# Placement arithmetic of the routed rows: from GpSimd to a prefix sum on VectorE

## The edit

POOL's 29 steps are cut to three. The gates' sum and reciprocal, the positions and the indices are made by DVE. Instead of a chain over four tiles, DVE takes one prefix sum (`tensor_tensor_scan`) over 8 experts x (start, 4 tile counts), in which a factor of zero in `r_keep` restarts the sum at each expert. `first_choice` and `second_choice` move to the head of slots 0 and 2, behind `low_q` and ahead of the first clip; the scan (`positions`) goes to the same place in slot 3, and the rest (`indices`) behind `low_k` of slot 3. POOL labels the rows in slot 2, behind its root, and in slot 3 does the last two gate operations and the scatters, behind its root. ACT copies counts and ranks apart and takes the exponential of the logits ahead of tile 5's instead of behind tile 7's. The first two passes land in a lead of four units at the front of each region, so nothing has to be thrown away; `sorted_rows` grows from 35072 to 44288 rows, of which the experts read as many as before.

```diff
+        self.LEAD = 2 * self.N // self.U
+        self.REG = self.B * self.N // self.U + 1 + self.LEAD
...
+    r_count, r_run = sb("r_count", [P, E, QT + 1]), sb("r_run", [P, E, QT + 1])
+    r_next, r_keep = r_count[:, :, 0], sb("r_keep", [P, E, QT + 1])
...
-        def route_scatter(b):
...
-            for t in range(QT):
-                then(b, pool.tensor_tensor(r_pos[:, t], r_rank[:, 0, t], r_next[:], ALU.add))
-                then(b, pool.tensor_tensor(r_next[:], r_rank[:, 1, t], r_next[:], ALU.add))
...
+        def label_rows(b):
+
             step[0] = 0
+            then(b, pool.tensor_scalar(xn_rows[:, :, D], xn_rows[:, :, D], float(N), None, ALU.add))
+            pool.wait_ge(s_rboth, b + 1)
+            pool.sem_inc(s_rpass, 1)
+            then(b, pool.tensor_scalar(xn_rows[:, :, D + 1], r_best[0], float(E), None, ALU.add))
+
+        def scatter_rows(b):
+            pool.wait_ge(s_rtot, b + 1)
+            then(b, pool.tensor_tensor(xn_rows[:, :, D + 2], r_less[:, :, E], r_rtot, ALU.mult))
+            pool.tensor_tensor(xn_rows[:, :, D + 3], r_rtot, xn_rows[:, :, D + 2], ALU.subtract).then_inc(s_rmeta, 1)
+            pool.wait_ge(s_rmeta, b + 1)
+            pool.sem_inc(s_rpass, 1)
+            pool.wait_ge(s_ridx, b + 1)
+            pool.sem_inc(s_rpass, 1)
             for t in range(QT):
...
+            if p == 2:
+                label_rows(b)
             if p == 3:
-                route_scatter(b)
+                scatter_rows(b)
...
             exps(4)
             evict("v")
+            if p == 2:
+                act.wait_ge(s_rmax, b + 1)
+                act.activation(r_less[:], r_less[:], ACT.Exp).then_inc(s_rexp, 1)
             exps(5)
...
+        def positions(b):
+
+            v.wait_ge(s_rrank, b + 1)
+            then(b, v.tensor_tensor_scan(r_run[:].rearrange("p e t -> p (e t)"), keep, r_count[:].rearrange("p e t -> p (e t)"), 0.0, ALU.mult, ALU.add))
+            v.tensor_copy(r_next, r_run[:, :, QT])
+            then(b, v.tensor_tensor(r_pos[:], r_rank[:], r_run[:, :, 0:QT].rearrange("p e t -> p t e"), ALU.add))
+
+        def indices(b):
+
+            then(b, v.tensor_tensor(r_sel_all[:], r_sel_all[:], r_pos[:].unsqueeze(1).broadcast_to((P, 2, QT, E)), ALU.mult))
+            then(b, v.tensor_reduce(r_posf, r_sel_all[:], AX.X, ALU.add))
+            v.tensor_copy(r_idx_all[:], r_posf).then_inc(s_ridx, 1)
+            v.wait_ge(s_rexp, b + 1)
+            then(b, v.tensor_reduce(r_tot, r_less[:, :, 0:E], AX.X, ALU.add))
+            v.reciprocal(r_rtot, r_tot).then_inc(s_rtot, 1)
...
+            if p == 0:
+                first_choice(b)
+            if p == 2:
+                second_choice(b)
+            if p == 3:
+                positions(b)
             clip(0)
...
+            if p == 3:
+                indices(b)
...
-            if p == 0:
-                first_choice(b)
-            if p == 1:
-                second_choice(b)
...
-        v.wait_ge(*att["scattered"])
```

More of the change, by code:

```diff
@@ L482, in attention @@
     lg = logits[:, 0:QT]
-    r_pos, r_tmp, r_both = (sb(f"r_{n}", [P, QT, E]) for n in ("pos", "tmp", "both"))
-    r_below = r_both
+    r_tmp, r_both = (sb(f"r_{n}", [P, QT, E]) for n in ("tmp", "both"))
+    r_below = r_pos = r_both
     r_less = sb("r_less", [P, QT, E + 1])
[L486 to L494, removed]
+    r_sel_all = sb("r_sel", [P, 2, QT, E])
+    r_sel = [r_sel_all[:, n] for n in range(2)]
+    r_rank = sb("r_rank", [P, QT, E])
+    r_count, r_run = sb("r_count", [P, E, QT + 1]), sb("r_run", [P, E, QT + 1])
+    r_next, r_keep = r_count[:, :, 0], sb("r_keep", [P, E, QT + 1])
+    r_few = sb("r_few", [P, 4, QT])
+    r_mx, r_tot = r_few[:, 0], r_few[:, 1]
+    r_best = [r_few[:, 2 + n] for n in range(2)]
+    r_rtot, r_posf = r_mx, r_rank[:, 0:2, 0:QT]
+    r_idx_all = sb("r_idx", [P, 2, QT], I32)
+    r_idx = [r_idx_all[:, n] for n in range(2)]
     scores = [ps(f"scores{i}", [P, 2, N]) for i in range(2)]
@@ L707, in gpsimd @@
         pool.memset(lg, 0.0)
[L708 removed]
+        pool.memset(r_keep[:, :, 0], 0.0)
+        pool.memset(r_keep[:, :, 1:], 1.0)
         number(e_less[:], [[1, E]], -E, 0)
[L710 to L712 removed]
+        number(region[:], [[sh.REG * sh.U, E]], sh.LEAD * sh.U, 0)
+        number(r_next[:, 2:], [[sh.REG * sh.U, E - 2]], (sh.LEAD + 2 * sh.REG) * sh.U, 0)
+        number(r_next[:, 0:2], [[sh.REG * sh.U, 2]], sh.LEAD * sh.U - 2 * N, 0)
         pool.wait_ge(s_tri, 1)
@@ L730, in gpsimd @@
         pool.wait_ge(s_zeroed, 3)
+        number(xn_rows[:, :, D], [[1, QT]], 1 - 3 * N, QT)
         def rstd(i, n):
@@ L747, in then @@
             ins.then_inc(s_rstep, 1)
-            pool.wait_ge(s_rstep, b * ROUTE_STEPS + step[0])
+            pool.wait_ge(s_rstep, b * META_STEPS + step[0])
             pool.sem_inc(s_rpass, 1)
[L751 to L755, removed]
@@ L1295, in slot @@
                 act.wait_ge(s_rps, b + 1)
-                act.activation(r_rank[:].rearrange("p n t e -> p (n t e)"), sum_ps[:, before_p % 2, 0:2 * QT * E], ACT.Copy).then_inc(s_rrank, 1)
+                ranks, counts = (sum_ps[:, before_p % 2, QT * E * n:QT * E * (n + 1)] for n in range(2))
+                act.activation(r_count[:, :, 1:], counts.rearrange("p (t e) -> p e t", e=E), ACT.Copy)
+                act.activation(r_rank[:].rearrange("p t e -> p (t e)"), ranks, ACT.Copy).then_inc(s_rrank, 1)
             if last(b) and p == PAIRS - 2:
@@ L1302, in slot @@
             exps(6, 7)
-            if p == 2:
-                act.wait_ge(s_rmax, b + 1)
-                act.activation(r_less[:], r_less[:], ACT.Exp).then_inc(s_rexp, 1)
             if p == NORMS - 1 or p < NORMS and not last(b):
```

34 lines of the change are left out of this document (8 added, 26 removed).

## What the kernel has to compute

```python
x = x + xattn(layernorm(x), ctx)        # 16 heads of 64, rope on k, clip to +-11, softmax, Wo
h = layernorm(x)
probs = softmax(h @ router_w)           # 8 experts
top_k_prob, top_k_idx = top_k(probs, 2)
gates = sum(top_k_prob * one_hot(top_k_idx, 8))
x = x + shared_expert(h) + sum_e gates[..., e] * expert_e(h)
expert(h) = gelu(h @ up) @ down         # 256 -> 1024 -> 256
```

## Baseline

| | |
|---|---|
| median of 3 runs | 2309.79 us (2309.04 to 2312.92) |
| profiled execution | 2322.06 us, its span 2320.3 us |
| mean granted TensorE clock | 0.975 of full speed |
| busy in the span: PE | 2174.2 us, 94% |
| DVE | 1776.5 us, 77% |
| ACT | 1355.4 us, 58% |
| POOL | 589.9 us, 25% |
| attention stage | about the first 1640 us of the span |

### Its profile

One profiled execution on the slowest core, in us unless ns is written; L12 is line 12 of the kernel. 1 busy time (PEld: TensorE's weight loads), 2 busy tenths in 40 slices (PEclk: granted clock), 3 DMA queues, 4 the chain that ended last, 5 costly groups with the idle time before them and its releaser, 6 DMA issues. The chain is left out here.

```text
span 2320.3 us, 49719 instructions
## 1 busy us (share of the span) xinstructions
PE 2174.2 (94%) x18066; PEld 1589.8 (69%) x18066; DVE 1776.5 (77%) x2439; ACT 1355.4 (58%) x1958; POOL 589.9 (25%) x565
## 2 busy tenths in 40 slices
PE   6989997998899799989979998999989999999999
PEld 5655664665566466556646655665679999999998
DVE  7969896896989689688968978889643555556775
ACT  6655664565566456656655665556533555556775
POOL 2160133116013401601240151032240032223222
PEclk9999998999999899989989998999999999999999
DMA  7225234422523442252244225213245445455783
GB/s 257 79 86 171 75 95 120 128 74 83 171 82 87 124 125 82 81 171 84 83 128 119 88 79 173 75 51 120 100 154 189 142 126 147 120 141 157 222 226 96
DMA packets 151603, 284.82 MB, mean 123 GB/s; under 512 B 33856, under 2 KB 79808, under 8 KB 149376
## 3 DMA queue, kind: packets, MB, share of 16 engines
q1 hardware_dynamic: 136000, 260.96, 36.6%
q0 software_dynamic: 15152, 21.15, 4.5%
q10 hardware_dynamic: 288, 0.26, 0.0%
HBM read 178.30 MB, written 69.93 MB: 107 GB/s over the span
## 5 line engine op out<-in xcount | busy, mean ns | idle before, releaser
L1139 ACT ACTIVATE probs<-scores 128x1024 f32<-128x1024 f32 x512 | 503.5, 1024 | 332.4 <-PE scores L838 320.7
L838 PE MATMUL scores<-q_split,k_split 64*128 64x512 f32 x3072 | 425.0, 402 | 87.7 <-ACT probs L1139 87.7
L972 PE MATMUL sum_ps<-probs,v_nat 128*64 128x512 f32 x2056 | 483.2, 605 | 11.5 <-DVE probs L1350 11.1
L1487 DVE TENSOR_TENSOR sums<-sums,probs 128x1024 f32<-128x1024 f32 x384 | 470.3, 1225 | 13.0 <-DVE probs L1350 0.5
L838 PEld LDWEIGHTS scores<-q_split,k_split 64*128 64x128 f32 x3072 | 286.7, 189 | 147.3 <-ACT probs L1139 94.8
L1350 DVE TENSOR_SCALAR probs<-probs 128x2048 f32<-128x2048 f32 x256 | 313.3, 1224 | 96.9 <-ACT probs L1139 96.1
L2068 PE MATMUL sum_ps<-down,hid_split 128*128 128x256 f32 x2640 | 354.6, 284 | 5.5 <-issue 5.4
L2068 PEld LDWEIGHTS sum_ps<-down,hid_split 128*128 128x128 f32 x2640 | 342.6, 192 | 21.8 <-issue 9.8
L2042 PE MATMUL scores<-xT,up 128*128 128x512 f32 (+1 forms) x1680 | 348.5, 349 | 0.5 <-issue 0.3
L972 PEld LDWEIGHTS sum_ps<-probs,v_nat 128*64 128x64 f32 x2056 | 137.1, 138 | 244.9 <-issue 196.6
L2206 DVE TENSOR_TENSOR hid_split<-hid,hid_split 128x512 fp32r<-128x512 f32 x204 | 141.1, 692 | 194.1 <-ACT hid_split L2132 189.6
(11 more groups left out here) (273 smaller groups left out, 2519.0 us busy)
## 6 DMA issues: line engine op xcount, KB each, us to landing
k_two<-k_two SPq DMA_DIRECT2D x252, 128.0 KB
w_all<-wpack SPq DMA_DIRECT2D x60, 512.0 KB, 4.5
raw<-L_ffn_routed_up SPq DMA_DIRECT2D x27, 1024.0 KB, 6.3
raw<-L_ffn_routed_down SPq DMA_DIRECT2D x27, 1024.0 KB, 5.8
rden<-rden_rows SPq DMA_DIRECT2D x128, 128.0 KB, 3.0
ctx_parts<-stage SPq DMA_DIRECT2D x28, 512.0 KB, 3.4
ctx_all<-ctx_parts SPq DMA_DIRECT2D x14, 1024.0 KB, 7.2
normedT<-stage SPq DMA_DIRECT2D x18, 512.0 KB, 3.4
```

Of the source, the lines that this page charges most:

```text
L838: last = pe.matmul(scores[j % 2][:, head], k_split[i][own, a, j * P:(j + 1) * P], q_split[i][own, m], start=n == 0, stop=n == 2)
L972: last = pe.matmul(sum_ps[64 * head:64 * head + 64, p % 2], v_nat[p // 2 % 2][:, j, cols:cols + 64], probs[:, j % PROBS, head], start=j == ...
L1139: act.activation(probs[:, j % PROBS], scores[j % 2][:], ACT.Exp, scale=float(HD) ** -0.5).then_inc(s_exp, 1)
L1487: v.tensor_tensor(to, to, probs[:, j % PROBS], ALU.add).then_inc(s_add, 1)
```

## On the chip

Run time went down by 5.0%.

| | before | changed kernel |
|---|---|---|
| median of the runs | 2309.59 us | **2193.94 us** (4 runs, 2189.39 to 2197.49) |
| profiled execution, its span | 2322.06, 2320.3 us | 2197.49, 2195.7 us |
| mean granted clock | 0.975 | 0.997 |
| PE busy | 94% | 98% |

The change makes the kernel 5.0% faster: the ratio is 0.9495, with a 95% interval of 0.9475 to 0.9516. The forecast was 2183 us with a range of 2170 to 2216, so the time lies inside the range and 10.9 us above the number.

What follows compares the result with a forecast made beforehand. PE, busy for 94% of the span, was taken as the bound. The sum 2322.06 − 118 − 11 + 2 = 2195, with the profiled execution 12.3 us above the median, gave 2183 us, range 2170 to 2216.

Steps and rivals of the forecast that it cites:

- The chain stall: Slot 4: DVE's n_shift waits 118.3 us in all for POOL's root behind 29 steps; the change removes this in the loop.
- Its price: PE's slot 5 would shrink to slot 0's length, 16.86 us a batch, 118 us over seven slots.
- if PE's slot 5 stays above 22 us: Sign of a wrong prediction; the forecast had PE's slot 5 at 20.9 to 21.3 us.
- 2 us of loss on DVE: DVE, no longer standing still beside POOL's scatters, would lose 2 us in all; bounds 0 and 60 us.
- Slot 2's wait: PE's 11.3 us wait at slot 2's start would go through moving the first choice to slot 0's head: 11 us gained.
- New work of DVE at zero: Slot 3: positions (0.9 us) and indices (1.2 us) fit idle places of 2.27 and 1.63 us, costing zero.
- no idle time left in slot 3: Sign of a wrong prediction: DVE's idle places in slot 3, forecast to stay above zero, are used up.
- the first rival: VectorE turns into the bound, the new DVE and ACT work no longer hidden: 2190 to 2208 us; chance 12%.
- The base: The sum started from the profiled execution, 2322.06 us, which lies 12.3 us above the median; that was subtracted.
- The third rival: GpSimd and VectorE lock each other at the scatters, 5.1 us each: 2238 us, 2279 at its end; chance 10%.
- The second: Rival: another wait takes over in slot 4, ACT's normalization waiting for the scatters: 2298 to 2310 us; chance 3%.
- the fourth: Rival: without PE's pauses the loop's clock is held low, making the kernel slower than before: 2358 us; chance 2%.

Runs made afterwards that it cites:

- e3_chain_20: Changed kernel with 20 idle POOL additions ahead of the gates in slot 3: 2267.05 us, ratio 0.9813 to the kernel before.
- e4_choice_only: Kernel before with only both choices moved to the heads of slots 0 and 2, POOL keeping its chain: 2296.18 us, ratio 0.9938.
- e1_choice_back: Changed kernel with both choices back at the ends of slots 0 and 1: 2210.22 us, ratio 0.9559 to the kernel before.
- e9_indices_head: Changed kernel with the indices moved to the head of slot 3, ahead of DVE's first clip: 2187.68 us, ratio 0.9471 to the kernel before.
- e5_swap: Changed kernel with DVE taking the moments ahead of the product L1512 in slot 4: 2194.92 us, ratio 0.9495 to the kernel before.
- e12_chain_4: Changed kernel with 4 idle POOL additions ahead of the gates in slot 3: 2203.07 us, ratio 0.9528 to the kernel before.
- c0_after_again: The changed kernel run again unaltered, as yardstick for the runs beside it: 2194.49 us, ratio 0.9497 to the kernel before.
- e2_chain_8: Changed kernel with 8 idle POOL additions ahead of the gates in slot 3: 2215.07 us, ratio 0.9584 to the kernel before.

## Review

### Why the prediction was right, and which terms were off

**The chain stall: right in its mechanism.** No wait of `n_shift` in the loop, no low clock there but for the piece in batch 0, scatters at 1.50 us against 1.52 forecast. The first of them started 3.3 us behind the root of slot 3 (some 3 forecast), and 4.7 us were to spare (5 forecast). The mean clock is 0.997 (0.995 forecast). `e3_chain_20` brings the stall back with nothing but time on POOL, and `e4_choice_only` shows that the choices had no part in it.

**Its price: the term that was off most.** "Seven slots, 7 × 16.86 = 118 us" put slot 5 at the length of slot 0. The measured gain is 104.8. Slot 5 is 159.6 − 7 × 20.87 = 13.5 us longer in sum than slot 0; of these, 6.8 are the wait for `ctx_all`, some 4.6 (seven of the eight pieces of 0.65) the wait for the clip, and 2.1 stand beside these waits. In batch 3 PE needs 4.44 us from the start of the weighted sums (728.87) to the sums behind them in slot 5 and 3.58 in slot 0, which is 0.23 more than the wait of 0.63, and at the load 0.07 more than the wait of 1.24. Why a wait costs more than its own length is not shown. The equality of work for PE was right. What I left out is that slot 5 also holds the reload of `ctx_all`, and follows a slot in which DVE has no time to spare. A 0.25 us wait for this load stood in the earlier trace rows already, and I read past it. There the load was issued as soon as PE was done and still landed a little late, so there was no time to spare for a later issue. What makes the read-back of the denominators, and with it the issue, later in the changed kernel is not shown. My criterion "if PE's slot 5 stays above 22 us" was met: its mean is 22.8. By the slot's length the step was wrong: 104.8 us in place of 118. The time came out inside the range all the same, as the range was 46 us wide.

**2 us of loss on DVE: too little, and at the wrong place.** I looked for it at the scatters. Slot 4 of DVE grew from 21.64 to 22.50 us, 0.86 a batch and 6 us in seven, and it comes from L1512, which takes 1.77 us beside POOL's stage in place of 0.69. In the kernel before the two did not meet in slot 4, because POOL did its stages of slot 4 only after its scatters, while DVE stood still; removing POOL's lateness made them meet. I had used this lock at slot 1 and did not ask where else it would strike.

**Slot 2's wait: 11 forecast, 11.7 measured**, less 1.1 for a longer slot 2. `e1_choice_back` brings its 11.2 us back. The idle time at the head of slot 0 shrank from 2.25 to 1.27 us in batch 3, about as forecast.

**New work of DVE at zero: half right.** The positions took 0.56 us (0.9 forecast) in an idle place that shrank by 0.5 us to 1.77. The indices took 2.06 us (1.2 forecast), because L1464 met POOL's stage and ran 1.31 us, and filled their 1.63 us and more. `e9_indices_head` gives the price of the place: by ratio 0.0026 × 2310 = 6.0 us, from the PE waits in slot 5. So this was no zero but a part of the 13.5 us, and one of the signs that I had named for a wrong prediction, no idle time left in slot 3, came at one of the two places. It is the mild end of the first rival.

**The base.** I subtracted 12.3 us because the profiled execution lay that much over the median. It lay there through a hole in the expert stage of that one execution, so the subtraction was right. Profile to profile the forecast of −127 stands against −124.6, but that nearness is luck: 10.4 us of the 124.6 are the hole. Against the median the loop's 113.3 us explain nearly all of the 115.7.

**The rivals.** VectorE as the bound came true in part: its list of times, 2190 to 2208, has the result in it, and the clip is one of the two things that PE waits for in slot 5. The forecast's own 2172 to 2195 has it too, so the time alone does not choose between them. But in most of the loop PE is still the later one. (Its own terms, 2183 + 17 + 3 + 3, end at 2206 and not at 2208.) The third rival, scatters five times as long, did not come: 1.50 us beside a DVE that hardly pauses, single ones up to 1.99. (The 5.1 us that it set for a scatter is about four times the 1.25 of the earlier trace rows, and no row gives it.) The second and the fourth did not come either.

The lock itself did come, at POOL's additions for the stages and not at its scatters: L1512 takes 1.77 us for 0.69, and `n_var` 1.09 or 2.34 for 0.16, each time beside a stage on POOL. The Trainium skill states it so (SBUF — State Buffer, "Who interferes with whom"): a VectorE instruction with two SBUF inputs and a GpSimd instruction that reads SBUF exclude each other for the whole length of the one that comes first. The swapped order in `e5_swap` agrees with it: 0.93 us of delay fall on an instruction of 0.16. The 2.34 us of `e12_chain_4` are more than one stage, though: there `n_var` stood through both.

The single pieces of 1.6 us in batch 0, in slot 6 in one profile and in slot 0 in another, are the clock too: in `c0_after_again` it is 0.50 from 46 to 48, behind a pause of 2.29 us.

**Not settled:** what the prefix sum itself is worth. No run has DVE take the chain over four tiles as POOL did; its eight steps at 0.24 us would be 1.9 us by estimate, in an idle place of 2.27 us. So it is shown that the chain had to leave POOL's way, and not that a scan had to replace it.

### What to carry to other kernels

When a stall goes, list what it covered: the transfer that lands just in time beside it, and the pairs of instructions on engines that share a port and that the stall kept apart in time. The length of a like slot bounds what can be won; it is not the forecast. New work for an engine belongs where its idle time is longest and where the neighbour that shares its port is quiet; moving five small instructions by one clip was worth 6 us here. An engine's time to spare, counted to the instruction that waits for it, says nothing of what its later instructions will block on their way: four additions that made nobody wait for the root cost 7 us.

### What the runs showed of the hardware that was not expected

- What a small POOL instruction costs depends on what DVE does at that moment. In `e3_chain_20` the same addition of 128x32 takes some 1.1 us beside clips and sums of DVE, and 0.24 us beside DVE's statistics. POOL and then DVE of that kernel:

```profile
733.47 1.08 POOL L773 TENSOR_TENSOR r_extra<-r_extra 128x32 f32<-128x32 f32 x1 [0.18 <-POOL r_extra L773]
...
739.34 0.24 POOL L773 TENSOR_TENSOR r_extra<-r_extra 128x32 f32<-128x32 f32 x1 [0.18 <-POOL r_extra L773]
```

```profile
731.97 2.48 DVE L1506 TENSOR_TENSOR sums<-sums,probs 128x1024 f32<-128x1024 f32 x2
...
738.16 1.39 DVE L1394 BATCH_NORM_STATS2 n_stats<-x_all 128x6 f32<-128x256 f32 x4
```

- An instruction of DVE with 4 elements a partition can take 2.34 us (`e12_chain_4`) when POOL runs two stages back to back. A clip with one input took 2.31 in place of 1.22 (`e2_chain_8`), beside the first of two such stages.
- A scan over 40 elements took 0.23 us; the estimate from the 0.52 us for 64 had been 0.4.
- One profiled execution can hold a pause of 11.65 us that the median of the runs doesn't show, and a short stretch at a low granted clock (0.72 over 6 us) that stands in another slot in the next profile. A sum made against a profile should be made against the stage it speaks of, not the whole span.
